# A mega-kernel of two decoder layers: expert gates mixed from repeated-column weights, a new plan, and identity products in planned TensorE gaps

**Profiler page.** The page is one execution under the profiler, slowest core; times in us unless marked ns, Lnnn a source line. Parts: engine busy times, 40 slices in busy tenths (PEclk is TensorE's granted clock), DMA queues, the critical chain, the costliest instruction groups (busy, mean ns, idle before and its releaser), DMA issues.

```text
span 943.1 us, 17002 instructions
## 1 busy us (share of the span) xinstructions
PE 825.2 (87%) x6194; PEld 543.0 (58%) x6194; DVE 717.5 (76%) x1704; ACT 575.4 (61%) x1180; POOL 439.3 (47%) x453
## 2 busy tenths in 40 slices
PE   1699997999999978789987999898999998877998
PEld 0445564655877732467863445565677774335776
DVE  3877876987787589787778788678878757979763
ACT  0348866886657553456643879596855756444672
POOL 4346554764553225553333566456655420555420
PEclk9889998999999999899986999998999999999998
DMA  7610000000000000000000000000000000000000
GB/s 102 145 34 1 1 2 1 2 1 2 1 1 1 1 1 0 1 1 1 7 18 0 1 2 1 1 2 1 2 2 1 1 1 1 0 1 1 2 7 17
DMA packets 30733, 8.69 MB, mean 9 GB/s; under 512 B 20451, under 2 KB 30267, under 8 KB 30651
## 3 DMA queue, kind: packets, MB, share of 16 engines
q1 hardware_dynamic: 25904, 7.23, 3.7%
q10 hardware_dynamic: 4747, 0.37, 0.4%
HBM read 6.55 MB, written 1.05 MB: 8 GB/s over the span
## 4 chain that ended last, share of the span: by engine, by line
PE 50%; DVE 29%; ACT 9%; issue 7%; POOL 4%; SPq 1%; DMA 0%; DVEq 0%; POOLq 0%; ACTq 0%
PE psum L800 7%; PE psum L808 6%; PE psum L951 5%; PE psum L970 4%; DVE nmax L1524 4%; PE psum L939 4%; ACT room_p L1270 4%; DVE scratch L1704 3%; DVE sm L1699 3%; PE psum L977 3%; PE psum L821 3%; DVE wide_k L1621 2%; DVE stat L1651 2%; DVE sm L1708 2%; PE psum L785 2%
## 5 line engine op out<-in xcount | busy, mean ns | idle before, releaser
L1920 POOL TENSOR_TENSOR room_p<-room_p,rrec 128x1024 f32<-128x1024 f32 (+3 forms) x128 | 159.4, 1253 | 101.8 <-DVE rrec L1528 101.3
L1270 ACT ACTIVATE room_p<-psum,nmax 128x512 f32<-128x512 f32 x256 | 173.4, 705 | 14.5 <-DVE nmax L1524 14.3
L1524 DVE TENSOR_REDUCE nmax<-psum 128x2 f32<-128x1024 f32 x128 | 153.9, 1209 | 25.5 <-PE psum L800 25.5
L1961 POOL TENSOR_TENSOR rstd<-var_eps,minus_half 128x2 f32<-128x2 f32 x96 | 67.5, 703 | 179.4 <-DVE var_eps L1662 166.5
L1979 POOL TENSOR_TENSOR scratch<-scratch,sm 128x616 f32<-128x616 f32 x64 | 78.1, 1229 | 104.2 <-DVE sm L1710 104.2
L800 PE MATMUL psum<-wide_k,wide_q 32*128 32x512 f32 x512 | 106.8, 644 | 16.2 <-DVE scratch L1540 8.1
L808 PEld LDWEIGHTS psum<-ident,room_p 128*128 128x128 f32 x640 | 70.3, 143 | 47.1 <-issue 30.8
L808 PE MATMUL psum<-ident,room_p 128*128 128x128 f32 x640 | 86.4, 282 | 2.8 <-DVE room_p L1540 2.6
L970 PE MATMUL psum<-wide_k,wide_q 128*128 128x308 f32 x256 | 80.2, 445 | 4.6 <-ACT wide_q L1466 2.2
L1400 ACT ACTIVATE wide_v<-psum 77x1024 f32<-77x1024 f32 x64 | 64.0, 1012 | 28.8 <-PE psum L977 28.6
L977 PE MATMUL psum<-ident,scratch 128*77 128x128 f32 x512 | 68.1, 277 | 8.0 <-POOL scratch L1979 5.0
(11 more groups left out here) (259 smaller groups left out, 1686.9 us busy)
## 6 DMA issues: line engine op xcount, KB each, us to landing
x_in<-in_x_dram SPq DMA_DIRECT2D x8, 128.0 KB, 2.3
li_a<-in_L_xattn_a_li_w_dram SPq DMA_DIRECT2D x4, 256.0 KB, 4.4
out_dram<-x SPq DMA_DIRECT2D x8, 128.0 KB, 1.8
wq_a<-in_L_xattn_a_wq_dram SPq DMA_DIRECT2D x2, 256.0 KB, 3.6
wo_a<-in_L_xattn_a_li_w_dram SPq DMA_DIRECT2D x2, 256.0 KB, 4.0
wide_o<-in_L_ffn_w_dram SPq DMA_DIRECT2D x2, 256.0 KB, 4.1
moe_w<-in_L_ffn_w_dram SPq DMA_DIRECT2D x2, 256.0 KB
wk_a<-in_L_xattn_a_wk_dram SPq DMA_DIRECT2D x1, 256.0 KB, 4.9
```

Source lines behind the costliest of these rows:

```text
L1270: ins = A(p_ring[:, n % P_RING, g, :], ps[:, k, :], ACT.Exp, bias=nmax[b][:, n % 2, g:g + 1], accum_out=rsum[b][:, n % 2, g:g + 1])
L1524: V.tensor_reduce(nmax[b][:, n % 2, 2 * p:2 * p + 2], ps, AX_X, ALU.max, negate=True).then_inc(*by("row_max", n, p))
L1920: G.tensor_tensor(part_p, part_p, last(rrec[b][:, n % 2, 2 * p:2 * p + 2], T - (n % NT) * P), ALU.mult).then_inc(*by("p_scaled", n, p))
L1961: return G.tensor_tensor(dst, src, minus_half[0:src.shape[0], :].to_broadcast([src.shape[0], n]), ALU.pow).then_inc(*by(*tell))
```

**Old kernel.**

| what | before |
|---|---|
| time, median of 3 | 950.37 us |
| the profiled execution's own time | 944.86 us |
| its span | 943.1 us |
| mean granted TensorE clock | 0.962 |
| TensorE (PE) busy | 825.2 us, 87% |
| weight loads (PEld) | 543.0 us, 58% |
| VectorE (DVE) busy | 717.5 us, 76% |
| ScalarE (ACT) busy | 575.4 us, 61% |
| GpSimd (POOL) busy | 439.3 us, 47% |

**Task.**

```python
x = x + L0_attn(ln(x))      # token shift, key and value products, exp, a linear scan over 64 states
x = x + L0_xattn(ln(x), ctx) # a1: causal self-attention, 16 heads of 32, + MLP; a2: cross-attention + MLP
x = x + L0_ffn(ln(x))       # relu MLP, hidden and second weights rounded to a 4-3 float
x = x + L1_attn(ln(x))      # gated linear attention over 256 x 256 with decay, 16 heads of 8
x = x + L1_xattn(ln(x), ctx) # cross-attention to the context, 16 heads of 8
x = x + L1_ffn(ln(x))       # 8 experts, the 2 best of each token:
#   gates = softmax(top 2 of cosine and route scores)
#   h = gelu(einsum('bsd,edh->bseh', x, w1) + b1)
#   out = einsum('bse,bsed->bsd', gates, einsum('bseh,ehd->bsed', h, w2) + b2)
```

**Patch.**

- The gates reach the mixing without being transposed first: a column of `gates` is repeated 64 times as weights, and the moving operand is the identity; each 64-row half of the array gives one expert's rows. The transposed gates are still made, for the second bias, whose product now comes last.
- All numbers of PLAN and LEAN are new, so all orders and bank choices are too. The plan is told that "prep" on VectorE waits for ScalarE and that its GpSimd part waits for VectorE.
- `room`, which waits for a bank, is called ahead of the waits for data in every TensorE part, and can put identity products ("fillers") into the bank just taken. FILLERS gives their number, in blocks of 128 columns, by lane, pass and part; the real product then overwrites them. The numbers add up to 168.
- GpSimd waits for its own last multiplication before `spread_keys("xa")`.

```diff
+FILLERS = {
+    (0, 0, ('in_norm', 0)): 6, (0, 0, ('mix_norm', 0)): 1, (0, 0, ('mixed', 0)): 3, (0, 0, ('a1_norm', 0)): 13, (0, 0, ('in_norm', 1)): 2,
+    (0, 0, ('mix_norm', 1)): 4, (0, 0, ('a1', 't', 15, 3)): 3, (0, 0, 'prep_w'): 2, (0, 0, 'gla_sq'): 2, (0, 0, ('xa_norm', 0)): 6,
+    (0, 0, ('xa_q', 0)): 5, (0, 0, ('xa_norm', 1)): 2, (0, 0, ('xa', 't', 1, 0)): 3, (0, 1, ('mix_norm', 0)): 1, (0, 1, ('mixed', 0)): 2,
+    (0, 1, ('a1_norm', 0)): 13, (0, 1, ('mix_norm', 1)): 4, (0, 1, ('a1', 't', 15, 3)): 3, (0, 1, 'gla_sq'): 2, (0, 1, ('xa_norm', 0)): 6,
+    (0, 1, ('xa_q', 0)): 5, (0, 1, ('xa_norm', 1)): 2, (0, 1, ('xa', 't', 1, 0)): 3, (1, 0, ('in_norm', 0)): 2, (1, 0, ('mix_norm', 0)): 3,
+    (1, 0, ('mixed', 0)): 2, (1, 0, ('mix_norm', 1)): 1, (1, 0, ('mixed', 1)): 2, (1, 0, ('a2_norm', 0)): 1, (1, 0, ('a2_mlp', 0)): 2,
+    (1, 0, ('gla_norm', 0)): 3, (1, 0, ('ffn_norm', 1)): 2, (1, 0, ('ffn', 1)): 3, (1, 0, ('gla_norm', 1)): 2, (1, 0, ('gla', 'g', 0)): 1,
+    (1, 0, ('xa_norm', 0)): 3, (1, 0, ('xa_q', 0)): 2, (1, 0, ('xa', 's', 0, 0)): 3, (1, 0, ('xa', 'v', 1, 0)): 4, (1, 0, ('moe_route', 1)): 1,
+    (1, 1, ('mix_norm', 0)): 3, (1, 1, ('mixed', 0)): 2, (1, 1, ('in_norm', 1)): 3, (1, 1, ('mix_norm', 1)): 1, (1, 1, ('mixed', 1)): 2,
+    (1, 1, ('a2_norm', 0)): 1, (1, 1, ('a2_mlp', 0)): 2, (1, 1, ('gla_norm', 0)): 3, (1, 1, ('ffn_norm', 1)): 2, (1, 1, ('ffn', 1)): 3,
+    (1, 1, ('gla_norm', 1)): 2, (1, 1, ('gla', 'g', 0)): 1, (1, 1, ('xa_norm', 0)): 3, (1, 1, ('xa_q', 0)): 2, (1, 1, ('xa', 's', 0, 0)): 3,
+    (1, 1, ('xa', 'v', 1, 0)): 4, (1, 1, ('moe_route', 1)): 1,
 }
...
         at = chain(h, ("moe_gates", h), at, ("dve", 0.7))
-        at = chain(h, ("moe_gates_fm", h), at, ("pe", 0.25, ("one", "gatesT", h)), ("act", 0.4))
         for j in range(2):
-            part(h, ("moe_mix", h, j), "pe", 0.88, at, opens=[(("one", "gate_fm", h, j), (("moe_mix", h, j), "dve"))])
+            part(h, ("moe_mix", h, j), "pe", 0.9, at, opens=[(("one", "gate_fm", h, j), (("moe_mix", h, j), "dve"))])
+        fm = chain(h, ("moe_gates_fm", h), at, ("pe", 0.25, ("one", "gatesT", h)), ("act", 0.4))
         for j in range(2):
             end = part(h, ("moe_mix", h, j), "dve", 0.65, (("moe_mix", h, j), "pe"), (("moe_hid", h, j), "act"))
-        chain(h, ("moe_out", h), end, ("pe", 2.5, ("one", "moe", h)), ("dve", 0.4))
+        part(h, ("moe_out", h), "pe", 2.5, end, fm, opens=[(("one", "moe", h), (("moe_out", h), "dve"))])
+        part(h, ("moe_out", h), "dve", 0.4, (("moe_out", h), "pe"))
 
     for h in both:
         front(h)
...
         part("m", "prep", "act", 0.3)
-        part("m", "prep", "dve", 1.3, at)
-        chain("m", "prep", at, ("pool", 2.8))
+        part("m", "prep", "dve", 1.3, at, ("prep", "act"))
+        chain("m", "prep", ("prep", "dve"), ("pool", 2.8))
         chain("m", "prep_c", ("prep", "pool"), ("dve", 0.1))
...
-                def room(*key):
+                def room(*key, part=None):
+
                     name, _, before = SLOTS[(b, it) + key]
                     for other, n in before:
                         pe.wait_ge(sem("free_" + other), n)
-                    return slot(name), (sem("full_" + name), 1)
+                    ps = slot(name)
+                    n = FILLERS.get((b, it, part), 0)
+                    while n > 0:
+                        k = min(n, 4)
+                        out = ps[:, 0:k * P] if name.startswith("one") else ps[:, 0, 0:k * P]
+                        mm(out.rearrange("p (k t) -> p k t", k=k), ident[:, :], bc(ident[:, :], k), start=True, stop=True)
+                        n -= k
+                    return ps, (sem("full_" + name), 1)
...
-                need("w_a1")
-                for h in both:
-                    pe.wait_ge(*emptied("T", LN_A1, h))
                 for key, fm in (("q", fm1), ("k", fm2)):
                     for j in range(2):
-                        ps, full = room(key + "_a1", j)
+                        ps, full = room(key + "_a1", j, part=("a1_" + key, j))
+                        if key == "q" and j == 0:
+                            need("w_a1")
+                            for h in both:
+                                pe.wait_ge(*emptied("T", LN_A1, h))
                         for n in range(2):
                             m = mm(cut(ps[:, n, :]), fl({"q": wq, "k": wk}[key]["a1"])[:, tok(2 * j + n)], fm[b], start=True, stop=True)
                         m.then_inc(*full)
                         yield "a1_" + key, j
...
-                def turn(ln):
-
+                def turn(ln, tag):
+
+                    ps, full = room("T", ln, h, part=(tag, h))
                     pe.wait_ge(*at("normed", ln, h))
-                    ps, full = room("T", ln, h)
                     for n, i in mine:
                         m = pe.transpose(ps[:, tok(n)], normed_h[b][h][:, n, :], ident[:, :])
                     m.then_inc(*full)
...
-                yield from quarters("moe_hid", "hid_moe", fl(moe_w1))
-                pe.wait_ge(*at("gates", h))
-                ps, full = room("gatesT", h)
+                yield from quarters("moe_hid", "hid_moe", fl(moe_w1), LN_MOE)
+                for j in range(2):
+                    ps, full = room("gate_fm", h, j, part=("moe_mix", h, j))
+                    if j == 0:
+                        pe.wait_ge(*at("gates", h))
+                    for n in range(2):
+                        m_ = 2 * j + n
+                        for t, i in mine:
+                            for k in range(2):
+                                m = mm(ps[64 * k:64 * k + 64, n * TH + t * P:n * TH + (t + 1) * P], gates[b][h][:, t, 2 * m_ + k:2 * m_ + k + 1].to_broadcast([P, 64]), ident[:, :],
+                                       start=True, stop=True, tile_position=(0, 64 * k))
+                    m.then_inc(*full)
+                    yield "moe_mix", h, j
+                ps, full = room("gatesT", h, part=("moe_gates_fm", h))
                 for n, i in mine:
                     m = pe.transpose(ps[0:NX, tok(n)], gates[b][h][:, n, :], ident[:, :])
                 m.then_inc(*full)
                 yield "moe_gates_fm", h
+                ps, full = room("moe", h, part=("moe_out", h))
+                pe.wait_ge(*emptied("gate_fm", h, 1))
                 pe.wait_ge(*emptied("gatesT", h))
-                for j in range(2):
-                    ps, full = room("gate_fm", h, j)
-                    for n in range(2):
-                        m = mm(ps[:, half(n)], expert_rows[:, 2 * j + n, :], gatesT[b][h], start=True, stop=True)
-                    m.then_inc(*full)
-                    yield "moe_mix", h, j
-                pe.wait_ge(*emptied("gate_fm", h, 1))
-                ps, full = room("moe", h)
                 for n, i in mine:
-                    mm(ps[:, tok(n)], gatesT[b][h][:, tok(n)], moe_b2[:, :], start=True, stop=False)
                     for k in range(NM):
-                        m = mm(ps[:, tok(n)], wide_q[b][:, k, tok(i)], moe_w2[:, k, :], start=False, stop=(k == NM - 1))
+                        mm(ps[:, tok(n)], wide_q[b][:, k, tok(i)], moe_w2[:, k, :], start=(n == 0 and k == 0), stop=False)
+                for n, i in mine:
+                    m = mm(ps[:, tok(n)], gatesT[b][h][:, tok(n)], moe_b2[:, :], start=False, stop=(n == 1))
                 m.then_inc(*full)
                 yield "moe_out", h
...
+                pool.wait_ge(*at("q_applied", G_PAIRS - 1, 1))
                 spread_keys("xa")
                 yield "keys_xa"
```

More of the change, by code:

```diff
@@ L68 @@
[L68 to L77, removed]
@@ L83 @@
-    "xa.x.act": 0.88, "xa_norm.act": 0.17, "xa_norm.dve": 0.34, "xa_norm.pe": 0.08, "xa_out.dve": 0.64,
-    "xa_out.pe": 1.08, "xa_out.pool": 0.24, "xa_q.act": 0.48, "xa_q.pe": 0.79, "y_a1.pool": 0.9,
-    "y_a2.pool": 0.24, "y_b1.pool": 0.69, "y_b2.pool": 2.67, "y_xa.pool": 1.26,
[13 rows of a table added]
+    "ck_xa.pe": 2.09, "ck_xa.pool": 1.33, "ctx_norm.act": 0.31, "ctx_norm.dve": 0.11, "ctx_norm.pe": 0.39,
+    "ctx_stats.dve": 0.56, "ctx_stats.pool": 0.69, "ffn.dve": 1.93, "ffn.pe": 0.29, "ffn.pool": 0.25,
+    "ffn_hid.act": 0.4, "ffn_hid.pe": 1.24, "ffn_norm.act": 0.25, "ffn_norm.dve": 0.67, "ffn_norm.pe": 0.39,
@@ new lines @@
+    "gla.c.dve": 1.86, "gla.g.pe": 2.38, "gla.q.pool": 1, "gla.s.pe": 2.57, "gla.u.dve": 0.61,
+    "gla_exp.act": 1.34, "gla_in.act": 0.38, "gla_in.dve": 0.95, "gla_in.pe": 3.02, "gla_log.act": 0.57,
+    "gla_log.dve": 0.78, "gla_norm.act": 0.22, "gla_norm.dve": 0.47, "gla_norm.pe": 0.14, "gla_out.dve": 1.27,
+    "gla_out.pe": 1, "gla_out.pool": 0.28, "gla_ready.dve": 1.9, "gla_rms.act": 1.95, "gla_rms.dve": 2.62,
+    "gla_rms.pe": 0.53, "gla_soft.act": 2.14, "gla_sq.act": 0.66, "gla_sq.dve": 1.38, "gla_sq.pe": 1.03,
@@ new lines @@
+    "gla_sum.act": 1.79, "in_norm.act": 0.4, "in_norm.dve": 0.33, "in_norm.pe": 0.58, "in_stats.dve": 0.31,
+    "in_stats.pool": 0.64, "keys_a2.pool": 3.46, "keys_xa.pool": 2.44, "ln1_norm.dve": 2.26,
```

(153 more changed lines are left out.)

50 lines of the change are left out of this document (4 added, 46 removed), and 52 rows, old and new, of tables (LEAN, PLAN).

**Predicted.** TensorE's pace was taken as the main limit, with short dependent steps on other engines idling it around pass changes. Terms 7 - 4 + 2 + 6 made 11 us less: 939 us, between 921 and 955.

**Outcome.** New time over old: 0.9766, so faster.

The changed kernel takes 927.52 us, median of 4 runs (926.91 to 930.11), against 950.35 us (949.33 to 950.82) for the kernel before: ratio 0.9766, 95% interval 0.9746 to 0.9786. That is 22.8 us less; 11.4 were forecast, and the time lies inside the stated range. The profiled execution took 927.56 us with a span of 925.8 us; that of before (944.86 us) was quicker than any other measured run of that kernel (946.61 to 951.96 us over all sets), so the spans differ by 17.3 us only, and some of what the kernel before usually loses is in no trace.

What follows compares the result with a forecast made beforehand.

Steps and rivals of the forecast that it cites:

- The gate change gives 2 us at the end and elsewhere almost nothing: Before the mixing: a transpose, a ScalarE copy and their handoffs leave the path, giving 2 us at the kernel's end.
- 7 us won back by the identity products, 4 lost: In TensorE's gaps: 168 blocks, 38 us in all, win back about 7 us and lose about 4 where gaps are shorter.
- the four or five slow places: Places where the identity products were expected to win back 1.6 us each, about 7 us together.
- The slow place that was named: The attention that starts slowly: query and key products of 8.85 us against about 7.3, with 13 blocks right before it.
- The order is worth 6 us: Whole kernel: the new order, its plan knowing the preparation's two waits, gives perhaps 6 us, the least certain term.
- Twice the columns on halves of the array are level: In the mixing: the new products have twice the columns but work on halves of the array, so were priced level.
- The way to the other side: The new order's gaps don't exist on the chip; half of the 38 us delays real products: about 960 us; slower overall 0.21.

**Why the prediction was right in direction and half the size.**

**The main cause.** Two changes, each worth about 10 us, make up the 22.8: the new way of making the gates and the identity products. The new gates alone (the mixing from repeated columns and the second bias last), put into the kernel before with its order untouched, took 940.30 us, 9.8 less than before. The changed kernel without its identity products took 937.38 us, so they give the last 9.9 us. Between these two stands the new order, 2 to 3 us; the intervals of the two ratios to the kernel before (0.9880 to 0.9925 and 0.9850 to 0.9888) overlap, so its own worth is not clear of zero. The shares depend on the path: with the new order first, the order costs 17.7 us and the gates then give 29.6. In the changed kernel itself, putting the old mixing back costs 29.2 us, and 16.1 of them are TensorE's clock, which falls behind products that use 8 of the 128 rows.

**"The gate change gives 2 us at the end and elsewhere almost nothing": the term that was mis-sized most.** It was priced as a transpose, a ScalarE copy and their handoffs taken off the path, from a copy at 930.16 us and a mixing at 932.78. But between the two TensorE worked on the output products of another half, and in all of the kernel before it waited 0.5 us for that copy. The larger part, in the changed order, is another mechanism, TensorE's clock. The old mixing multiplied with weights of 8 rows; in the changed order the granted clock fell to 0.50 behind such products even while TensorE was busy without a gap. With the old mixing in the changed order the kernel took 956.69 us; with the same order, columns and waiting points but the weights filled up with zeros to 128 rows it took 940.56. These 16.1 us are the rows alone. The other 13.0 us up to 927.52 are mostly waits: TensorE was idle 9.5 us more, and 8.7 us of waits in that trace end with ScalarE's copy. In the old order the split of the 9.8 us was not measured: the traces show two falls of the clock gone, the second bias's new place is worth an estimated 3 to 4 us, and the two profiled spans differ by 4.8 us only, because the profiled execution of the kernel before was a quick one.

The Trainium skill, "TensorE: Matmul & The Clock Gate", section "Why this matters for your kernels", names idle gaps between bursts as what drops the clock. The trace agrees where TensorE waits (0.64 and 0.67 in the half-idle stretches from 490 to 510 us of the kernel before, with waits of 2.02 and 2.59 us in them), but not with the old mixing in the changed order: ahead of its first fall no gap was longer than 0.83 us, and the waits were the same with 128 rows, where the clock stayed at 1.00. The same section says that a product with few rows takes the same time as one with 128; the trace agrees, 1.96 against 1.97 us.

**The evidence was in the profile before.** The eight hidden-layer products of 3.46 us that were read as the price of a gap at the change of pass stood 0.4 us behind an 8-row product, in a stretch where TensorE was busy 6.00 of 6.00 us at a clock of 0.72. A clock that falls while the engine is busy is not explained by idle time.

**"7 us won back by the identity products, 4 lost": right sign, three times too small.** Net 9.9 us instead of 3. The mechanism was the forecast one, but it works over longer stretches than the four or five slow places. The stretch from the first linear-attention product to the next pass went from 199 to 193 us with its clock from 0.92 to 0.99, the same one in the second pass from 173 to 170.8 us. The slow place that was named gave little in the changed order: the query and key products behind the change of pass took 9.05 us without the blocks and 8.50 with them. In the old order, with the same blocks, they took 7.14 us instead of 8.85, just about the 1.6 us forecast for such a place. That the blocks cost something where no gap is was right as well: in that old order they raised the mean clock from 0.962 to 0.972 and made the kernel 5.7 us slower (954.93 us).

**"The order is worth 6 us": mis-sized, and not a number of its own.** With the new gates it is 2 to 3 us. With the old mixing and no blocks the new order is 17.7 us slower than the old (966.94 us), since it puts two groups of mixings close together, behind which the clock falls. With the new gates in both, and no blocks, the new order has TensorE idle 105.5 us instead of 123.0 but busy 831.5 instead of 815.3, at a mean clock of 0.957 against 0.969 (one profiled execution of each): it fills TensorE better, and the lower clock takes nearly all of that back. The order is good only with the gates for which it was searched.

**"Twice the columns on halves of the array are level": right.** A half's mixing took 1.97 us against 1.99.

**The way to the other side** (gaps that do not exist on the chip, so that the blocks push real work) did not happen in the order for which the blocks were placed, and did in the other one.

**Where luck came in.** The sign of the sum was right, but the term called least certain, the order, would have made it wrong by itself; it was the gates, priced at 2 us, that carried the result.

Left open: why the query and key products of the second pass are still slow with blocks ahead of them in one lane; how the 13.0 us divide between the waits themselves and what they delay; what the second bias's new place gives by itself; why some 8-row groups bring no fall. None of these was tried.

**What to carry to other kernels.**

Look at the granted clock against the busy time of the same stretch: low clock with a half-idle TensorE (5.05 of 10 us, 0.64) asks for fuller gaps, low clock with a busy TensorE (6.00 of 6 us, 0.72) asks which products ran just before. A product that used 8 rows of the array took as long as a full one here (1.96 against 1.97 us) and could halve the speed of the next 8 to 17 us; zero rows up to 128, or another form of the product that fills the array, took no more time (1.97 us both). Filler products pay where the order really has gaps, so place them last, on the final order, and measure again if the order moves: the same blocks gave 9.9 us in one order and cost 5.7 in the other. And count a change's parts in both orders before you name its worth.

**What the runs showed of the hardware that was not expected.**

- Products of 8 rows and 256 columns in groups of four calls (1.96 us), with waits of 0.83 and 0.55 us around them, brought the granted clock from 1.00 to 0.50, and it stayed there for over 10 us of work without a gap (3.78 us for output products that take 1.95). The same products with 128 rows, 120 of them zero in the weights, left it at 1.00. So in this kernel the rows that a product spans count, and zeros in 120 of them as weights did no harm; in the moving operand 64 of the rows were zero too, and what its values do was not tried apart. Of eight smaller groups (two calls, 1.13 us) in the first pass of the kernel before, one brought a fall.
- Products on the two column halves of the array ran side by side in fp32, by their time: 16 calls of 128 columns in 1.97 us, where 16 calls of 128 columns on the whole array took 3.73 us just ahead of them.
- A higher mean clock is not a shorter time: runs at 0.970 to 0.972 (the blocks in the old order) took 954.93 us in the median, runs at 0.957 to 0.965 (the changed kernel without blocks) 937.38.
